# The order of VectorE's weight splits, of the context copies and of the first output tile in a one-core vision transformer layer

## The diff under test

On VectorE the six splits of the first feed-forward piece are put in other places: 0, 1 and 2 each stand behind a `normalise` and 3, 4 and 5 behind the last one, ahead of the first residual; `own_values` 4 to 7 stand two and two between the differences. On TensorE `wo(0)` stands ahead of `av(6)`. On ScalarE `ctx_high(0)` and `ctx_high(1)` stand about the last two copies of `pt` otherwise than before.

```diff
--- before.py
+++ after.py
@@ -529,11 +529,11 @@
                 if u >= 2:
                     ct(2 * u - 4)
                     ct(2 * u - 3)
+            wo(0)
             av(6)
             av(7)
             ct(4)
             ct(5)
-            wo(0)
             wo(1)
             ct(6)
             ct(7)
@@ -792,14 +792,15 @@
                 last.then_inc(S["a_chi"], 2)
 
             for u in range(4):
+                if u == 3:
+                    ctx_high(0)
                 for p in (2 * u, 2 * u + 1):
                     act.wait_ge(S["p_pt"], p + 1)
                     A(PT[:, p].rearrange("p r q -> p (r q)"), PS[0:BLOCK, (7, 0)[p % 2], 0:LANES * QROWS],
                       ACT.Copy).then_inc(S["a_pth"], 1)
                 if u < 3:
                     exps(u + 1)
-                if u >= 2:
-                    ctx_high(u - 2)
+            ctx_high(1)
             ctx_high(2)
             ctx_high(3)
             root(3)
@@ -1154,20 +1155,20 @@
 
             for i in range(4):
                 own_values(i)
+            differences(0)
+            own_values(4)
+            own_values(5)
+            differences(1)
+            own_values(6)
+            own_values(7)
+            differences(2)
+            normalise(0)
             ffn_low(0, 0)
+            differences(3)
+            normalise(1)
             ffn_low(0, 1)
-            differences(0)
-            for i in range(4, 7):
-                own_values(i)
-            for u in range(4):
-                if u < 3:
-                    differences(u + 1)
-                if u == 0:
-                    own_values(7)
-                if u >= 1:
-                    normalise(u - 1)
-                for q in ((), (2, 3, 4), (5,), ())[u]:
-                    ffn_low(0, q)
+            normalise(2)
+            ffn_low(0, 2)
             def add_attention(t):
                 dve.wait_ge(S["p_wo"], (2, 2, 4, 4, 5)[t])
                 return V.scalar_tensor_tensor(
@@ -1175,6 +1176,8 @@
                     scalar=1.0, in1=h1[:, t, :], op0=ALU.mult, op1=ALU.add)
 
             normalise(3)
+            for q in range(3, 6):
+                ffn_low(0, q)
             residual(1, add_attention, (0, 1))
 
             V.memset(ah[:, :, N:NPAD], 0.0)
```

## What the kernel has to compute

```python
h = concatenate([cls, tok(x)])                      # 16 x 37 x 192
def attn(x):
    q, k, v = (x @ w_q.T + b_q), (x @ w_k.T + b_k), (x @ w_v.T + b_v)   # 12 heads of 16
    scores = einsum('bhqd,bhkd->bhqk', q, k) * scale + mask
    ctx = einsum('bhqk,bhkd->bhqd', softmax(scores), v)
    return ctx @ w_o.T + b_o
h = h + attn(layernorm(h))
h = h + ffn(layernorm(h))       # alpha * shared + (1 - alpha) * sum of two gated experts
```

## Baseline

| | |
|---|---|
| median of 3 runs | 172.95 us (172.73 to 174.1) |
| profiled execution, own time | 172.75 us |
| profiled execution, span | 170.9 us |
| mean granted TensorE clock | 0.97 |
| PE / DVE / ACT / POOL busy | 149.0 / 121.2 / 90.8 / 41.2 us |

### One profiled run, no edit

How to read it: one execution, slowest core, us unless ns; L and a number is a source line. 1 busy time by engine, 2 the same in 40 slices (tenths; PEclk the granted TensorE clock), 3 DMA queues, 4 the chain that set the end, 5 groups by cost and what they waited for, 6 DMA issues and landing times.

```text
span 170.9 us, 4275 instructions
## 1 busy us (share of the span) xinstructions
PE 149.0 (87%) x1714; PEld 115.8 (68%) x1714; DVE 121.2 (71%) x297; ACT 90.8 (53%) x198; POOL 41.2 (24%) x55
## 2 busy tenths in 40 slices
PE   0439999998899889669998689999899999999992
PEld 0218777943569778568954468788777778888781
DVE  6299969898999997933377399876795752533753
ACT  0598779544669255251328768666645444343340
POOL 0000010000000000000000044337947858578430
PEclk9999999999999999965699999999999999999999
DMA  5999946700000000029960000048100000000003
GB/s 165 390 362 364 333 86 196 312 3 0 0 0 4 4 4 4 4 45 391 333 249 0 4 0 0 8 172 335 62 4 0 0 0 4 4 0 4 0 0 106
DMA packets 7391, 16.89 MB, mean 99 GB/s; under 512 B 800, under 2 KB 3612, under 8 KB 7372
## 3 DMA queue, kind: packets, MB, share of 16 engines
q1 hardware_dynamic: 7012, 16.29, 27.3%
q10 hardware_dynamic: 360, 0.34, 0.7%
HBM read 16.15 MB, written 0.47 MB: 97 GB/s over the span
## 4 chain that ended last, share of the span: by engine, by line
PE 57%; DVE 24%; ACT 7%; issue 5%; ACTq 3%; POOL 2%; DVEq 0%; POOLq 0%
PE PS L582 20%; PE PS L610 11%; PE PS L324 3%; PE PS L415 3%; DVE xsq L1130 3%; DVE mx L1126 2%; DVE piece L968 2%; PE PS L477 2%; PE PS L345 2%; PE PS L347 2%; PE PS L348 2%; PE PS L427 2%; DVE hn L1053 2%; PE PS L311 2%; POOL vhl L865 1%
## 5 line engine op out<-in xcount | busy, mean ns | idle before, releaser
L874 POOL TENSOR_TENSOR kq<-vhl,kq 128x296 f16<-128x296 f32 x35 | 28.7, 819 | 93.8 <-ACT kq L826 93.8
L1271 DVE SCALAR_TENSOR_TENSOR vhl<-PS,vhl 128x296 f32<-128x296 f32 x36 | 16.7, 465 | 21.0 <-POOL vhl L865 12.1
L819 ACT ACTIVATE vhl<-PS 128x296 f32<-128x296 f32 x36 | 14.9, 416 | 26.2 <-PE PS L582 26.2
L826 ACT ACTIVATE kq<-vhl 128x296 f16<-128x296 f32 x36 | 16.0, 446 | 5.7 <-DVE vhl L1271 5.7
L865 POOL TENSOR_TENSOR vhl<-vhl,xs 128x296 f32<-128x296 f32 x14 | 12.6, 901 | 5.5 <-issue 4.8
L1260 DVE TENSOR_TENSOR vhl<-vhl,xs 64x296 f32<-64x296 f32 (+1 forms) x18 | 10.2, 566 | 2.8 <-ACT vhl L819 2.6
L582 PE MATMUL PS<-XAh,piece 128*128 128x296 f16 x48 | 10.0, 289 | 2.0 <-DVE vhl L1271 1.9
L582 PE MATMUL PS<-XAh,slab 128*128 128x296 f16 x48 | 10.0, 290 | 0.9 <-DVE vhl L1271 0.9
L345 PE MATMUL PS<-whl,xhl 128*128 128x193 f16 (+1 forms) x40 | 10.5, 262 | 0.0
L925 DVE SCALAR_TENSOR_TENSOR we<-slab,gbs,we 128x192 f32<-128x192 f32 x24 | 8.1, 409 | 3.3 <-ACT we L666 3.3
L347 PE MATMUL PS<-whl,xhl 128*128 128x193 f16 (+1 forms) x40 | 10.4, 261 | 0.0
(11 more groups left out here) (217 smaller groups left out, 409.0 us busy)
## 6 DMA issues: line engine op xcount, KB each, us to landing
slab<-in_w_inner_dram SPq DMA_DIRECT2D x3, 960.0 KB, 9.7
xs<-gate_rows_dram SPq DMA_DIRECT2D x8, 296.0 KB, 5.5
xs<-in_x_inner_dram SPq DMA_DIRECT2D x3, 592.0 KB, 10.7
stage<-in_f_a_dram SPq DMA_DIRECT2D x2, 768.0 KB, 4.7
stage<-in_f_b_dram SPq DMA_DIRECT2D x2, 768.0 KB, 6.3
stage<-in_f_d_dram SPq DMA_DIRECT2D x2, 576.0 KB, 8.0
xhl<-in_f_a_dram SPq DMA_DIRECT2D x1, 768.0 KB, 5.2
xhl<-in_f_b_dram SPq DMA_DIRECT2D x1, 768.0 KB, 6.9
```

The costliest lines, as they stand in the source:

```text
L819: A(silu[:, i % 2, :], PS[:, 3 + 2 * (i % 2), 0:HALF], ACT.Silu, scale=1.0 / XW).then_inc(S["a_silu"], 1)
L826: A(ah[:, f % ABUF, half * HALF:(half + 1) * HALF], hf[:, i % 3, :], ACT.Copy).then_inc(S["a_ah"], 1)
L874: G.tensor_tensor(al[:, f % ABUF, cols], hf[:, i % 3, :], ah[:, f % ABUF, cols], ALU.subtract).then_inc(S["g_al"], 1)
L1271: V.scalar_tensor_tensor(out=hf[:, i % 3, :], in0=PS[:, 4 + 2 * (i % 2), 0:HALF], scalar=SH / XW, in1=src[:, i % 2, :], op0=ALU.mult, op1= ...
```

## A guess before measuring

It took attention to be bound by a TensorE-VectorE loop, then TensorE from 73.95 to 83.9 us. Gains of 2.4 and 3.5 less 1.0 give 4.9 us, so 168.1 us, range 166.6 to 170.8.

## Measured

New time over old: 0.9643, so faster.

The changed kernel takes 167.51 us (median of 4: 166.77, 167.0, 168.03 and 172.09) against 173.51 us for the kernel before (median of 4: 172.73 to 174.1). The profiled execution took 166.77 us, with a span of 165.0 us and a mean granted clock of 1.00. The clock has to be told with every time here: the three executions near 167 us ran at 1.00, the one at 172.09 us at 0.969, and it is left out of the ratio of the mean times, which is 0.9643 with a 95% interval of 0.9565 to 0.9721, or 3.6% faster.

A forecast was written before the change was run, and what follows sets the result against it.

The forecast's parts named there:

- Gain in the loop of attention: Four steps between TensorE and VectorE: with fewer splits ahead of the differences, last turned probabilities start about 2.4 us sooner.
- The clock's term: From last turned probabilities to second output tile: TensorE's clock stays full, 9.9 us shrink to about 6.4, 3.5 us gained.
- The three splits ahead of the first residual: On VectorE, about 2.5 us of splits against some 1.5 us of idle time at full clock: 1.0 us lost.
- The sum: Whole kernel: 2.4 + 3.5 - 1.0 = 4.9 us gained, the feed-forward stage only moving forward by it.
- If the clock falls all the same: Case that TensorE's clock does not stay full after attention: only the 2.4 us are left, about 170.5 us.
- The rival: TensorE idles some 2 us ahead of second layer norm, half clock in first feed-forward products costs some 5 us: 173 us.
- The later load of the second piece: Load issued later after the change, claimed to have some ten us to spare.

## Review

### Why the prediction came out right, and which of its terms were off

The forecast was 168.1 us, from 166.6 to 170.8, and faster with a chance of 0.92; 167.51 us was measured. The mechanism was right, two of its terms were mis-sized, and the two errors partly cancelled.

**The main cause is TensorE's clock.** Before the change TensorE idled 2.64 us for the last exponential of attention, and its granted clock then stood at 0.50 (1.2 GHz) for some 10 us in which it was busy without a break. When that idle time alone was filled with products that compute nothing, all work staying in its old order, the kernel before went from 172.98 to 168.02 us: 5.0 of the 6 us. In the traces, counted from the first score products of attention, it is 4.5 of 5.7 us. When the changed kernel was given two of its splits back ahead of the last differences, the gap was 2.85 us and the clock fell in four executions of four (171.67 us); with the same order and the gap filled the time was 169.35 us and the span some 3 us shorter (166.8 against 170.0 us). This agrees with the Trainium skill, "TensorE: Matmul & The Clock Gate", section "HAM oscillation — how this bites in real kernels", which describes how waits between groups of products let the clock drop, so that the next group starts at half speed. In the Trainium skill's example the waits are some 3 to 5 us long, those here 2.64 and 2.85 us.

**Gain in the loop of attention, where fewer splits stand ahead of the row maxima and differences, forecast 2.4 us: right.** The last turned probabilities started 2.8 us earlier in the traces of before and after (73.95 and 71.15 us), of which 0.2 us lay ahead of the loop. From the first score products it took 18.4 us to them in the kernel before, with its gap open or filled, and 15.8 us in the changed kernel: 2.6 us. TensorE's gap ahead of them shrank to 0.87 us, where about 1 us was forecast.

**The clock's term, forecast 3.5 us: too small.** I took it that TensorE's 9.9 us from the last turned probabilities to the second output tile would shrink to 6.4 us, as copies and divisions of other engines would begin to show between products. They hardly did: with the old order at full clock it was 5.51 us to the first residual (9.95 at half), so the term is 4.4 us there.

**The three splits ahead of the first residual, forecast 1.0 us against: too small at that place.** They follow from the same error: the second output tile was ready at 76.6 us, the splits (2.42 us) began at 76.53 us, and the residual started at 78.87 us. So 2.2 us showed and not 1.0. At the first residual the order's 2.6 us were thus given back but for 0.4; then 0.7 to 0.8 us were won again, because the third and fourth output tiles were ready by the time VectorE came to them. A changed kernel that leaves the three splits out took 166.22 us, 0.8 us less than one that has them and its short gap filled (167.0 us).

**The sum, forecast 4.9 us: 5.9 in the spans.** With TensorE's gap filled in both orders, so that the clock hardly differs, the new order alone is worth 1.0 us in the medians (168.02 and 167.0 us, of different sittings) and 1.2 in the traces, and not the 1.4 us that the forecast's own terms give for it (2.4 less 1.0); the clock is worth 5.0 us in the medians and 4.5 in the traces, and not 3.5.

**If the clock falls all the same, forecast 170.5 us: not borne out by the one execution there is.** The one execution of the changed kernel with a clock of 0.969 took 172.09 us, some 1 us less than the kernel before (172.78 to 173.51 us in its medians) and not 2.4. It has no trace, so where the rest went was not seen.

**The rival, a fall of the clock as TensorE is done before the three splits are: a shorter wait came, the fall did not.** Some 2 us of idle time were feared ahead of the second layer norm. The forecast overlooked that both kernels issue seventeen products there that compute nothing. After the change TensorE's last output tile ended at 79.4 us and its next needed work began at 84.18 us; these products filled that time but for 0.80 us, and the clock stayed at 1.00 in the profiled execution.

**The later load of the second piece, forecast with some ten us to spare: less, but enough.** It was issued from 79.04 us on and not from 74.55, had landed by 88 us at the latest, and was first read at 94.23 us, so some 6 us were left and nothing waited for it.

**What stays open.** The clock is not a fixed property of either order. Of eighteen listed executions of the kernel before, seventeen had a mean clock of 0.95 to 0.97 and one had 0.986 and took 167.3 us, as fast as the changed kernel. Of four of the changed kernel one had 0.969. In one execution of a kernel with the changed order on VectorE alone the clock fell three times, once ahead of attention and once in the feed-forward products, behind waits that the changed kernel passed at full clock. So the filled gap shows what the fall behind the 2.64 us costs, and not why a fall comes in one execution and not in another. The Trainium skill, in the same page's part "The HAM clock gate (the "warmup" mystery)", says of the switch to full speed that its moment differs from run to run with where the kernel lands in the monitor's own rhythm; the spread fits that, but no run here shows the rhythm. How often the changed kernel falls, and whether its remaining 0.87 us gap matters, would take many more executions.

### What to carry to other kernels

When a wait of the busiest engine is followed by a low granted clock, the wait can cost far more than its own length (here some 5 us behind 2.64 us): fill it first with products that compute nothing, as this measures the clock's price without moving any work. In a loop of two engines, work that nobody waits for belongs behind the step that the other engine waits for, but check what it lands in front of; here 2.2 of the 2.6 us won in the loop were lost at the next such step, and under 1 us of them came back behind it. With a clock that falls in some executions and not in others, list it beside every time, and compare orders with the gaps filled on both sides.

### What was not expected of the hardware

The same kernel in the same order took 171.7 to 174.3 us seventeen times and 167.3 us once, by the granted clock. The half clock lasted some 10 us in the kernel before (73.8 to 84.0 us), some 7 us in the changed kernel with two splits moved back and 3 to 4 us in one place of another run, with TensorE busy without a break each time. That last fall, at 44.2 us, came behind three waits of 0.67, 0.24 and 0.16 us that had no such effect in the seven other traces, nor had the 1.43 and 0.43 us of the same execution's third fall, near 99 us, in the changed kernel. And in two of the eight traces TensorE paused for 0.99 and 0.72 us after 70 of 96 score products, with nothing in the profile that it waited for.
